# Fewer unread products, other spacing in a 127-step scan, and another split of the last tokens

**Profiler page.** The page is one execution under the profiler, slowest core; times in us unless marked ns, Lnnn a source line. Parts: engine busy times, 40 slices in busy tenths (PEclk is TensorE's granted clock), DMA queues, the critical chain, the costliest instruction groups (busy, mean ns, idle before and its releaser), DMA issues.

```text
span 839.7 us, 17667 instructions
## 1 busy us (share of the span) xinstructions
PE 808.1 (96%) x6150; PEld 634.3 (76%) x6150; DVE 575.3 (69%) x2308; ACT 437.7 (52%) x1771; POOL 336.9 (40%) x356
## 2 busy tenths in 40 slices
PE   8899989999999999989999999999999899999997
PEld 6688878788887888878887788888877677555554
DVE  2978877878859976996699878967874775300122
ACT  1654756386637764755377466753652745211111
POOL 1616444435444644354455734563444343200000
PEclk9999999999999999999999999999999999855556
DMA  8910001000000010000000000000000000100111
GB/s 295 301 51 1 21 1 46 25 1 2 20 13 2 2 33 2 2 2 14 20 1 2 14 13 2 2 1 2 2 1 1 2 1 2 36 3 1 27 30 45
DMA packets 17227, 21.84 MB, mean 26 GB/s; under 512 B 3949, under 2 KB 13810, under 8 KB 16498
## 3 DMA queue, kind: packets, MB, share of 16 engines
q1 hardware_dynamic: 16850, 20.45, 8.0%
q10 hardware_dynamic: 288, 0.26, 0.1%
HBM read 17.82 MB, written 2.10 MB: 24 GB/s over the span
## 4 chain that ended last, share of the span: by engine, by line
PE 75%; DVE 12%; SPq 4%; issue 4%; ACT 3%; POOL 2%; DMA 0%; DVEq 0%; POOLq 0%
PE work_bank L652 20%; PE work_bank L661 15%; PE work_bank L869 7%; PE scores_bank L798 4%; PE work_bank L780 4%; PE scores_bank L622 4%; PE scores_bank L700 3%; PE work_bank L644 3%; PE work_bank L735 3%; DVE xn L1108 2%; DVE probsT L1195 2%; DVE probs L1090 2%; ACT probs L1319 2%; PE work_bank L861 2%; SPq L559 1%
## 5 line engine op out<-in xcount | busy, mean ns | idle before, releaser
L957 POOL TENSOR_TENSOR probs<-probs,rtotal 128x512 f32<-128x512 f32 (+1 forms) x164 | 165.8, 1024 | 217.0 <-DVE rtotal L1184 216.7
L1319 ACT ACTIVATE probs<-probs,nmx 128x128 f32<-128x128 f32 x512 | 198.0, 390 | 75.2 <-DVE nmx L1090 74.8
L1195 DVE COPY probsT<-work_bank 128x512 f32<-128x512 f32 (+1 forms) x164 | 106.6, 665 | 20.2 <-PE work_bank L869 19.7
L661 PE MATMUL work_bank<-L_w,hidden 128*128 128x256 f32 x512 | 113.6, 380 | 0.0
L661 PEld LDWEIGHTS work_bank<-L_w,hidden 128*128 128x128 f32 x512 | 96.1, 190 | 12.8 <-ACT hidden L1371 0.2
L1319 ACT ACTIVATION_READ_ACCUMULATOR probs<-probs,nmx 128x1 f32 x512 | 96.6, 189 | 0.0
L869 PE MATMUL work_bank<-ident,probs 128*128 128x128 f32 x640 | 92.8, 279 | 2.2 <-POOL probs L957 0.5
L869 PEld LDWEIGHTS work_bank<-ident,probs 128*128 128x128 f32 x640 | 72.7, 142 | 21.1 <-issue 10.0
L957 POOL TENSOR_TENSOR rstd<-veps,half 128x2 f32<-128x2 f32 (+1 forms) x59 | 40.6, 689 | 113.7 <-DVE veps L1141 113.5
L1379 ACT ACTIVATE L_w<-scores_bank 64x16 f32<-64x16 f32 x127 | 22.5, 177 | 93.7 <-PE scores_bank L798 93.7
L798 PEld LDWEIGHTS scores_bank<-L_w,a_t 64*64 64x64 f32 x252 | 35.0, 195 | 45.9 <-ACT L_w L1379 42.9
(11 more groups left out here) (188 smaller groups left out, 1568.1 us busy)
## 6 DMA issues: line engine op xcount, KB each, us to landing
L_w<-in_L_w SPq DMA_DIRECT2D x4, 1024.0 KB, 14.1
x_all<-in_x SPq DMA_DIRECT2D x8, 256.0 KB, 3.3
c_in<-in_ctx SPq DMA_DIRECT2D x8, 256.0 KB, 2.7
cT<-in_ctxT SPq DMA_DIRECT2D x8, 256.0 KB, 2.8
rows<-in_rows SPq DMA_DIRECT2D x1, 1280.0 KB, 8.4
bias<-in_mask SPq DMA_DIRECT2D x8, 128.0 KB, 2.3
out<-x_all SPq DMA_DIRECT2D x8, 128.0 KB, 2.4
L_wk<-in_L_wk SPq DMA_DIRECT2D x3, 256.0 KB, 3.8
```

The lines of the kernel that those rows point to most:

```text
L661: mm = nc.tensor.matmul(d[:, b * D:b * D + D], xT, w, start=(n == 0), stop=(n == len(todo) - 1))
L957: return nc.gpsimd.tensor_tensor(out, a0, a1, op)
L1195: nc.vector.tensor_copy(turn_slot(s, i, key)[:, 0:n], d[:, 0:n * P].rearrange("p (j k) -> p j k", j=n))\
L1319: ins = nc.scalar.activation(e_at[slot][:, j, :], src, ACT.Exp, bias=nmx[:, slot, j:j + 1], scale=1.0 if s == "C" else -1.0, accum_out=tot ...
```

**Starting point.**

- time, median of 3 (lowest to highest): 842.2 us (841.95 to 842.23)
- profiled execution: its time, its span: 841.51 us, 839.7 us
- busy: TensorE, VectorE, ScalarE, GpSimd: 808.1, 575.3, 437.7, 336.9 us
- chain that ended last: PE 75%, DVE 12%, SPq 4%, issue 4%, ACT 3%, POOL 2%
- mean granted TensorE clock: 0.933
- unread products into work banks (`occupy` with ident): 116, of 128 columns
- unread products in the scan: 64

**Task.**

```python
def step(s, u_t):
    s = jax.nn.silu(s @ A.T) + u_t          # 64 values of state for each of 16 batches
    return (s, s)
_, states = jax.lax.scan(step, zeros, U.transpose(1, 0, 2))      # 128 tokens, one after the other
ssm_out = jnp.einsum('tbs,sh->bth', states, Cmat)
x = residual + ssm_out
mod = program_probs.mean(axis=1) @ W_prog.T + b_prog
return x + mod[:, None, :]
```

**Patch.**

`OCCUPIED` goes from 28 places with 116 products to 14 places with 47. In the scan, 21 instead of 17 steps are put between the stages of the last half (three before the scores' second turn, then 2, 4, 2, 7, 3). The set of A times u for steps 64 to 95 is made after step 52 instead of 40. The first set is split: 14 batches before the drive of the last pair's first half, the last 2 batches after it. Tokens 64 to 95 are no longer added pair by pair: they too are copied to `late` and done for four batches in one product of 128 rows, from step 100 on; tokens 96 to 119 likewise with 96 rows from step 122 on; the last 8 tokens of all 16 batches are one product at the end. An unread product fills the steps from 108 to 121.

```diff
+ROUND_BEFORE_DRIVE = program("p").index(("C", NT, ("score",))) < program("p").index(("C", NT - 1, ("drive",)))
...
-FIRST, SECOND = 64, 32
-FIRST_FROM, SECOND_FROM = 67, 100
-
-
-STEPS_BEFORE = {("C", 8, ("turn", 2)): 4, ("C", 8, ("turn", 3)): 2, ("C", 8, ("turn", 1)): 1, ("C", 8, ("mix",)): 2,
-            ("C", 8, ("out",)): 1, ("C", 8, ("flip", "x7")): 5, ("C", 8, ("drive",)): 2}
-OCCUPIED = {("H", 0, ("flip", "x")): 20, ("H", 0, ("k",)): 6, ("H", 0, ("q",)): 3, ("A", 0, ("turn", 1)): 2,
-            ("A", 0, ("turn", 2)): 3, ("A", 0, ("turn", 3)): 3, ("A", 1, ("turn", 7)): 2,
-            ("M", 0, ("mix", "a")): 2, ("A", 2, ("mix", 0)): 9, ("B", 1, ("flip", "o")): 3,
-            ("B", 2, ("flip", "x4")): 2, ("A", 4, ("turn", 5)): 1, ("M", 4, ("flip", "x3")): 5,
-            ("M", 5, ("cross",)): 2, ("J", 6, ("k",)): 1, ("M", 7, ("self",)): 6, ("B", 7, ("flip", "x4")): 2,
-            ("C", 6, ("q",)): 1, ("B", 7, ("turn", 0)): 10, ("B", 7, ("mix", 0)): 3, ("B", 7, ("flip", "o")): 2,
-            ("B", 7, ("ffn1", 0)): 3, ("B", 8, ("flip", "o")): 2, ("C", 7, ("q",)): 3,
-            ("B", 8, ("flip", "x5")): 3, ("B", 8, ("ffn2",)): 2, ("C", 8, ("flip", "x6")): 4,
-            ("C", 7, ("flip", "x7")): 8, ("C", 7, ("drive",)): 3}
+FIRST, SECOND, THIRD, FOURTH = 64, 32, 24, 8
+SIDE = 4
+CUTS = (0, FIRST, FIRST + SECOND, FIRST + SECOND + THIRD, P)
+FIRST_FROM, SECOND_FROM, THIRD_FROM = 67, 100, 122
+
+
+STEPS_BEFORE = {("C", 8, ("turn", 2)): 3, ("C", 8, ("turn", 3)): 2, ("C", 8, ("mix",)): 4, ("C", 8, ("out",)): 2,
+            ("C", 8, ("flip", "x7")): 7, ("C", 8, ("drive",)): 3}
+OCCUPIED = {("H", 0, ("flip", "x")): 3, ("H", 0, ("k",)): 3, ("A", 0, ("turn", 1)): 4, ("A", 0, ("turn", 2)): 1,
+            ("A", 0, ("mix", 0)): 3, ("M", 0, ("mix", "a")): 1, ("M", 7, ("self",)): 4, ("B", 7, ("turn", 0)): 2,
+            ("B", 7, ("mix", 0)): 3, ("B", 7, ("flip", "o")): 1, ("B", 8, ("flip", "x5")): 2,
+            ("C", 8, ("flip", "x6")): 5, ("C", 7, ("q",)): 5, ("C", 7, ("flip", "x7")): 10}
...
-            for j in range(4):
-                sp.dma_start(late[32 * j:32 * j + 32, :, :],
-                             x7_all[FIRST + SECOND:P, :, :].rearrange("p (g j) d -> p g j d", j=4)[:, :, j, :])\
-                    .then_inc(late_moved, 16)
-            for n in range(2 * NT):
+            for k, n in ((1, SECOND), (2, THIRD)):
+                for j in range(SIDE):
+                    sp.dma_start(late[n * j:n * j + n, 4 * (k - 1):4 * k, :],
+                                 x7_all[CUTS[k]:CUTS[k + 1], :, :].rearrange("p (g j) d -> p g j d", j=SIDE)[:, :, j, :])\
+                        .then_inc(late_moved, 16)
+            for b in range(B):
+                sp.dma_start(late[FOURTH * b:FOURTH * b + FOURTH, 8, :], x7_all[CUTS[3]:P, b, :]).then_inc(last_moved, 16)
+            for n in range(NT):
                 sp.wait_ge(last_added, n + 1)
-                i, of = n % NT, slice(0, FIRST) if n < NT else slice(FIRST, FIRST + SECOND)
-                sp.dma_start(out[bass.ds(i * PAIR, PAIR), of].rearrange("b s d -> s b d"), x7(i)[of]).then_inc(out_stored, 16)
-            for j in (0, 1):
-                sp.wait_ge(late_added, 2)
-                sp.dma_start(out[:, FIRST + SECOND:P].rearrange("(g j) s d -> j s g d", j=4)[j], late[32 * j:32 * j + 32])\
+                sp.dma_start(out[bass.ds(n * PAIR, PAIR), 0:FIRST].rearrange("b s d -> s b d"), x7(n)[0:FIRST])\
                     .then_inc(out_stored, 16)
-            sp.wait_ge(out_stored, 16 * (2 * NT + 4))
+            sp.wait_ge(late_added, 2)
+            for j in range(SIDE):
+                sp.dma_start(out[:, CUTS[1]:CUTS[2]].rearrange("(g j) s d -> j s g d", j=SIDE)[j],
+                             late[SECOND * j:SECOND * j + SECOND, 0:4, :]).then_inc(out_stored, 16)
+            for h in range(2):
+                sp.wait_ge(late_added, 3 + h)
+                for j in (0, 1):
+                    sp.dma_start(out[:, CUTS[2]:CUTS[3]].rearrange("(g j) s d -> j s g d", j=SIDE)[j, :, 2 * h:2 * h + 2],
+                                 late[THIRD * j:THIRD * j + THIRD, 4 + 2 * h:6 + 2 * h, :]).then_inc(out_stored, 16)
+            sp.wait_ge(late_added, 5)
+            sp.dma_start(out[0:B // 2, CUTS[3]:P], late[0:P // 2, 8, :]).then_inc(out_stored, 16)
+            sp.wait_ge(out_stored, 16 * (NT + 4 + 8 + 2))
...
-            def from_u(n):
+            def from_u(n, b0=0, b1=B):
 
                 lo = 32 * n - 1 if n else 0
-                dst = s_bank[n][0:SS, 0:512] if n else s_bank[n][0:SS, B:512]
-                return nc.tensor.matmul(dst, a_t[:], u_all[:, lo:32 * n + 31, :], start=True, stop=(n == 0),
-                                        skip_group_check=True)
+                dst = s_bank[n][0:SS, :].rearrange("p (t b) -> p t b", b=B)
+                return nc.tensor.matmul(dst[:, 0 if n else 1:32, b0:b1], a_t[:], u_all[:, lo:32 * n + 31, b0:b1], start=(b0 == 0),
+                                        stop=(n == 0), skip_group_check=True)
...
+            def late_part(m, k):
+
+                g, lo = k // 2, (k % 2) * P
+                if k == 0:
+                    pe.wait_ge(states_ready, 2 + m)
+                    if m == 2:
+                        pe.wait_ge(last_added, NT)
+                rows_of = slice(0, SIDE * (SECOND, THIRD)[m - 1])
+                d = (s_bank[0], s_bank[1], w_bank[1], w_bank[2])[2 * (m - 1) + g // 2]
+                mm = nc.tensor.matmul(d[rows_of, (g % 2) * D + lo:(g % 2) * D + lo + P], stT[m][:, SIDE * g:SIDE * g + SIDE, :],
+                                      w_last[:, lo:lo + P], start=True, stop=True)
+                if k % 4 == 3:
+                    mm.then_inc(late_filled, 1)
+
+            scanned, part, parts, others = 0, 0, {1: 0, 2: 0}, False
+
+            def others_u():
+
+                nonlocal others
+                others = True
+                ready(exped, EXPED["C", NT, ("exp", 0)])
+                for at in emptied_last([("C", j, ("drive",)) for j in range(NT - 1)]):
+                    ready(*at)
+                from_u(0, 0, B - PAIR)
 
             def scan_step():
 
                 nonlocal scanned, part
                 t = scanned + 1
                 if t == 1:
+                    if not others:
+                        others_u()
                     ready(exped, EXPED["C", NT, ("exp", 3)])
-                    for at in emptied_last([("C", j, ("drive",)) for j in range(NT)]):
+                    for at in emptied_last([("C", NT - 1, ("drive",))]):
                         ready(*at)
-                    mm = from_u(0)
+                    mm = from_u(0, B - PAIR, B)
                 else:
                     pe.wait_ge(silued, t - 1)
                     mm = nc.tensor.matmul(s_bank[t // 32][0:SS, (t % 32) * B:(t % 32) * B + B], a_t[:],
                                           w_state[:, t - 1, :], start=False, stop=True, skip_group_check=True)
                 mm.then_inc(stepped, 1)
                 scanned = t
-                if t in (8, 40, 72):
-                    if t == 40:
+                if t in (8, 52, 72):
+                    if t == 52:
                         ready(*done("C", NT, "drive"))
-                    from_u(t // 32 + 1)
+                    from_u({8: 1, 52: 2, 72: 3}[t])
                 elif t < FIRST_FROM:
                     occupy(s_bank[3], 1)
-                if t >= (FIRST_FROM if part < 2 * B else SECOND_FROM) and t != 72:
+                elif part < 2 * B:
                     last_part(part)
                     part += 1
+                elif t >= SECOND_FROM and parts[1] < 2 * SIDE:
+                    late_part(1, parts[1])
+                    parts[1] += 1
+                elif t >= THIRD_FROM:
+                    late_part(2, parts[2])
+                    parts[2] += 1
+                else:
+                    if t < THIRD_FROM:
+                        ready(last_added, NT)
+                    occupy(w_bank[0], 1)
...
+                if (s, i, step) == ("C", NT - 1, ("drive",)) and ROUND_BEFORE_DRIVE:
+                    others_u()
...
-            pe.wait_ge(states_ready, 5)
-            for g in range(4):
-                for j in range(4):
-                    mm = nc.tensor.matmul(s_bank[g // 2][32 * j:32 * j + 32, (g % 2) * D:(g % 2) * D + D],
-                                          stT[:, 4 * g + j, FIRST + SECOND:P], w_last[:], start=True, stop=True)
-                if g % 2:
-                    mm.then_inc(late_filled, 1)
...
+            for k in range(parts[2], 2 * SIDE):
+                late_part(2, k)
+            pe.wait_ge(states_ready, 6)
+            nc.tensor.matmul(w_bank[3][:, 0:D], stT[3], w_last[:], start=True, stop=True).then_inc(late_filled, 1)
...
-            states(0, 32)
-            states(32, FIRST)
+            states(0, 0, 32)
+            states(0, 32, CUTS[1])
             for n in range(NT - 1):
                 add_last(n)
```

(101 more changed lines are left out.)

**After the run.** Run time went down by 4.7%.

The changed kernel takes 802.8 us (median of 4, 802.08 to 803.38) against 842.1 us for the kernel before on the same chip (median of 4, 841.88 to 842.23): a ratio of 0.953, with a 95% interval of 0.9517 to 0.955.

A forecast was written before the change was run, and what follows sets the result against it. The prediction took TensorE to bound the kernel almost everywhere. It subtracted 2.5 us at the end, 1.3 at the scan's start and 2 for removed unread products from 842.2, giving 836.4 us, between 830 and 842 us.

The forecast's parts named there:

- The change keeps one such filler of 128 columns in nearly every step, so I expect neither a higher clock there nor much shorter steps: Scan running alone, 730 to 740 us, at half clock: a filler stays in nearly every step, so clock and steps barely change.
- the start of the scan: Scan start: 0.7 us saved by moving most of a set before the drive, plus a 0.74 us wait filled; about 1.3 us.
- The sum of the gains: Whole kernel: 2.5 us at the end, 1.3 at the scan's start, 2 from unread products removed in other stages.
- The end: After the last step: only two parts and one product of 128 rows left, saving 2 to 3 us, say 2.5.
- The 69 unread products fewer in the stages before: Stages outside the scan: 16 us of products removed, most in waits; 2 us gained, mainly at the very start and last pair.
- The way to a slower kernel: Dense part: idle stretches halve the clock, say 8 us more, giving about 846 us; chance of slower 0.12.

**Why the prediction was right in direction and wrong in size.**

The prediction was 836.4 us, between 830 and 842 us; the changed kernel took 802.8 us. The main cause of the 39 us is TensorE's clock in the scan. In the kernel before, TensorE waited 0.74 us for VectorE among the thin steps of the scan (a product of 16 columns and an unread one of 128 each), just ahead of the last flip, a product with the identity before the last half's drive. Its granted clock fell from 1.00 to 0.50 at about 728 us, within a microsecond of that wait, and stayed there for the next 100 us, although TensorE counted as busy all the time: a step with its unread product took 0.89 instead of 0.55 us. The change puts seven instead of five steps ahead of that flip, the wait is gone, and the clock stays up until 777 us; the scan takes 82.3 instead of 115.8 us. With three unread products (made only to occupy TensorE) put into that wait, and nothing else, the kernel before went from 842.4 to 801.5 us. With the wait put back into the changed kernel, by moving two steps behind the flip, it took 835.8 us. (The Trainium skill, in "TensorE: Matmul & The Clock Gate", "What's actually happening", says that this clock has a half and a full state, chosen by how busy the engine has been recently. The trace agrees with the two states, 0.50 and 1.00, that is 1.2 and 2.4 GHz; the busy time of the profile doesn't tell them apart, since TensorE counts as busy for all 10 us from 730 to 740 us in both kernels.)

Point by point:

- "The change keeps one such filler of 128 columns in nearly every step, so I expect neither a higher clock there nor much shorter steps": this, on the 127 steps of the scan, is the step that failed. It took the half clock for something that such steps always get. But the trace of before had the same steps at 0.55 us and full clock from 715 to 726 us, and the clock fell right behind the idle stretch. The prediction named that wait, counted filling it as worth no more than its length (some 0.6 of the 1.3 us for the start of the scan), and put the clock behind it at nothing; that clock was worth some 33 us (802.8 against 835.8 us with the wait put back).
- The sum of the gains, 2.5 + 1.3 + 2 = 5.8 us, is near what the change is worth without the clock: 842.36 - 835.82 = 6.5 us, with the wait put back. Term by term it fits less well, so that is in part luck.
- The end, with fewer products behind the last step: expected 2 to 3 us, say 2.5; measured 2.6 us (8.6 to 6.0 us from the last silu to the end). Right.
- The start of the scan: expected 0.7 us from the split of the first set of A times u. The lead of the changed kernel did grow by 0.7 us there, from 2.8 to 3.5 us, but TensorE then waited 0.43 us for the first silu, and 0.2 us were left (3.0 us at the next step).
- The 69 unread products fewer in the stages before: expected 2 us, measured 2.9 us up to the last pair's scores. (They start at 705.7 to 706.8 us in the four profiles with the new places, and at 708.3 to 710.0 us in the four with the old ones, whatever else was changed.) At the very start the fewer products gave nothing: the changed kernel was 4.9 us ahead at 20 us, and lost it in a wait of 5.27 us that the chain leads back to the load of a mask, and then 1.5 us more, as the clock behind that wait was down (0.63 on average from 39.8 to 44.4 us).
- The way to a slower kernel, a lower clock in the dense stages for want of those products: it shows (0.91 from 30 to 50 us and from 650 to 670 us, where both had been 1.00), but it is small against the rest, and the kernel before had a dip of its own (0.83 from 120 to 140 us, where the changed kernel has 0.91).
- Not foreseen: eight steps with the wide parts of four batches (128 columns of weights) take 0.63 us each, and the clock falls behind them, at 777 us. With one more unread product in those steps and the later ones with wide parts, the clock stayed at 1.00 through the scan, and the time was 801.2 us.

Next to the three unread products, the rest of the change brings nothing that these runs can show: the kernel before with those alone took 801.5 us (ratio 0.9482 to 0.9533), the whole change 802.8 us (0.9517 to 0.955). What the change gains ahead of the scan and at its end, 3.0 and 2.6 us, it loses by the half clock from 777 us on, by estimate some 6 us (19 steps of about 0.33 us more). The later place of the second set of A times u shows no clear effect: with it back at step 40, the changed kernel took 804.1 us, and its clock fell behind the same eight steps.

What stays open is how near the edge the scan's start is. The changed kernel has a wait of 0.43 us at its first step and keeps the clock. With the old places of unread products it had one of 0.32 us behind the third step, and lost the clock in two of four executions; with one more step put into that wait it kept it in four of four. Whether it was that wait, or where it fell in time, the runs don't tell.

**What to carry to other kernels.**

In a long chain of thin TensorE steps, price an idle stretch by what the clock behind it costs and not by its length: look in the windows for where the granted clock falls, and at what TensorE did in the microseconds before. If the same step is seen at both clocks, the slow one isn't given; fill the wait before the fall with work or with unread products, as few as it takes, and check every later place where the steps hold other products.

**What was unexpected of the hardware.**

A TensorE that counts as fully busy can stay at half clock for 100 us: the kernel before shows 100.00 of 100.00 us busy at 0.50 from 730 to 830 us. The steps hold the full clock for 60 us once they have it (730 to 790 us with the three unread products), but never raised it again in any profile here. In the kernel before it rose only when the chain ended and 16 narrow products came one behind the other; busy time by stage of the kernel before:

```profile
832.00:833.00 1.00, 1.00 (x16) 0.53 (x12) 0.37 (x1) 0.00 (x0) 0.00 (x0) 0.50 0.00 0
833.00:834.00 1.00, 1.00 (x20) 0.50 (x16) 0.41 (x1) 0.00 (x0) 0.00 (x0) 0.70 0.32 78
834.00:835.00 1.00, 1.00 (x19) 0.79 (x9) 0.71 (x2) 0.00 (x0) 0.00 (x0) 1.00 0.03 4
```

And neither the length of a wait nor the spacing of the steps alone tells whether the clock falls. A wait of 0.82 us in the kernel before, among the products of the layers ahead of the scan, left it at 1.00 (timeline of TensorE, then busy time by stage):

```profile
705.53 0.44 PE L644 MATMUL work_bank<-ident,xn 128*128 128x128 f32 x2 [0.82 <-DVE xn L1108]
```

```profile
700.00:710.00 10.00, 8.56 (x108) 6.19 (x107) 5.89 (x17) 2.40 (x13) 3.57 (x5) 1.00 0.01 2
```

Steps 0.55 to 0.58 us apart kept the clock for tens of microseconds, and behind eight steps 0.63 us apart it fell; but with one unread product more in each, 0.97 us apart, it held.
